# VectorE and ScalarE side work of a fused attention loop moved to other units of the group

## The diff under test

On ScalarE `o_hi_part` goes from behind unit 1 to behind unit 2 of each pair's four. On VectorE `invert` goes from unit 1 (and 5) to unit 2 (and 6), `spread_copy` from units 3 and 7 to units 0 and 4 of the next stretch, `o_scale` from unit 0 to 1, `o_lo_part` from unit 2 to 3 (of four). TensorE's list is the same. The tail behind the loop is written to match.

```diff
@@ ScalarE, attend(g, u)
-                if u % 4 == 1 and not (isinstance(g, int) and g < 2):
+                if u % 4 == 2 and not (isinstance(g, int) and g < 2):
                     o_hi_part(g - 2, u // 4)
@@ VectorE, attend(g, u)
                 nc.vector.tensor_reduce(lift[:, u % 4:u % 4 + 1], nmax[:, u % 4, :], AX.X, ALU.add).then_inc(lifted, 1)
-                if u == 5:
+                if u == 6:
                     invert(g, 0)
-                if u == 1 and not first:
+                if u == 2 and not first:
                     invert(g - 1, 1)
-                if u == 7 and not first:
-                    spread_copy(g - 1, 0)
                 if g >= 2:
-                    if u == 3:
-                        spread_copy(g - 2, 1)
                     if u % 4 == 0:
+                        spread_copy(g - 2, u // 4)
+                    if u % 4 == 1:
                         o_scale(g - 2, u // 4)
-                    if u % 4 == 2:
+                    if u % 4 == 3:
                         o_lo_part(g - 2, u // 4)
@@ VectorE, behind the loop
             invert(G - 1, 1)
-            o_scale(G - 2, 0)
-            o_lo_part(G - 2, 0)
-            for g, pair in ((G - 2, 1), (G - 1, 0), (G - 1, 1)):
-                spread_copy(g, pair)
-                o_scale(g, pair)
-                o_lo_part(g, pair)
+            for g in (G - 2, G - 1):
+                for pair in range(2):
+                    spread_copy(g, pair)
+                    o_scale(g, pair)
+                    o_lo_part(g, pair)
```

## What the kernel has to compute

```python
scores = jnp.einsum('bhqd,bhkd->bhqk', q, k) * scale + attention_mask
attn = jax.nn.softmax(scores.astype(jnp.float32), axis=-1).astype(q.dtype)
out = jnp.einsum('bhqk,bhkd->bhqd', attn, v)
out = out.transpose(0, 2, 1, 3).reshape(B, Q, NUM_HEADS * HEAD_DIM)
return out @ o_proj_w.T
```

## Where the time went without the edit

| | before |
|---|---|
| median of 3 runs | 651.99 us |
| profiled execution, its own time | 652.14 us |
| its span in the trace | 650.3 us |
| PE busy | 599.2 us (92%) |
| DVE busy | 460.5 us (71%) |
| ACT busy | 408.0 us (63%) |
| POOL busy | 261.5 us (40%) |
| first and last start of the 128 mask operations (line 1153) | 299.9 and 491.1 us |

### Profiler output for the unedited kernel

One profiled execution on the slowest core, in us unless ns is written; L12 is line 12 of the kernel. 1 busy time (PEld: TensorE's weight loads), 2 busy tenths in 40 slices (PEclk: granted clock), 3 DMA queues, 4 the chain that ended last, 5 costly groups with the idle time before them and its releaser, 6 DMA issues.

```text
span 650.3 us, 11304 instructions
## 1 busy us (share of the span) xinstructions
PE 599.2 (92%) x2898; PEld 278.8 (43%) x2898; DVE 460.5 (71%) x1083; ACT 408.0 (63%) x1115; POOL 261.5 (40%) x203
## 2 busy tenths in 40 slices
PE   3969999999998999998899999999998999995997
PEld 1434544444443444443344444444444444443443
DVE  4896886676666687887788888888886644567333
ACT  4866434655553577788999999999995443532200
POOL 0390013344520255556877777777773000003000
PEclk9999999999999999999999999999999999995999
DMA  7931102444420279886999999898999656410001
GB/s 209 423 118 64 66 1 82 161 162 161 161 70 27 50 173 216 203 187 121 186 180 191 169 170 170 168 170 170 165 175 237 225 192 235 156 61 0 1 2 66
DMA packets 179602, 93.41 MB, mean 144 GB/s; under 512 B 170344, under 2 KB 170472, under 8 KB 175728
## 3 DMA queue, kind: packets, MB, share of 16 engines
q1 hardware_dynamic: 179568, 93.02, 57.0%
HBM read 50.00 MB, written 1.05 MB: 78 GB/s over the span
## 4 chain that ended last, share of the span: by engine, by line
PE 29%; POOL 26%; issue 25%; DVE 11%; ACT 4%; DMA 2%; POOLq 1%; SPq 0%; DVEq 0%; ACTq 0%
PE bank L1309 25%; POOL arena L483 20%; POOL arena L473 5%; PE bank L1622 1%; DMA arena<-in_stream 1%; PE bank L1656 1%; DVE arena L997 1%; DVE arena L963 1%; DVE arena L1005 1%; DMA arena<-in_ffn_scale 1%; DVE arena L819 1%; DVE arena L883 1%; DVE arena L1056 1%; ACT arena L609 1%; ACT arena L527 1%
## 5 line engine op out<-in xcount | busy, mean ns | idle before, releaser
L1309 PE MATMUL bank<-arena 128*128 128x512 f16 (+1 forms) x2448 | 550.4, 381 | 38.3 <-DVE arena L1134 12.6
L1309 PEld LDWEIGHTS bank<-arena 128*128 128x128 f16 (+1 forms) x2448 | 235.6, 98 | 331.9 <-issue 44.2
L483 POOL TENSOR_TENSOR arena<-arena 128x512 f16<-128x512 f32 x128 | 148.3, 1159 | 46.2 <-ACT arena L726 45.3
L731 ACT ACTIVATE arena<-arena,lift 128x512 f32<-128x512 f32 x128 | 91.8, 717 | 14.2 <-DVE lift L1156 10.0
L809 DVE SCALAR_TENSOR_TENSOR arena<-arena 128x512 f16<-128x512 f32 (+1 forms) x104 | 72.3, 749 | 34.6 <-ACT arena L507 34.6
L1153 DVE CUSTOM_DVE_ANT_0 arena<-bank,arena 128x512 f32<-128x512 f32 x128 | 87.6, 684 | 4.8 <-POOL arena L483 4.1
L507 ACT ACTIVATE arena<-arena 128x512 f16<-128x512 f32 (+1 forms) x104 | 57.6, 616 | 39.7 <-PE bank L1309 34.6
L726 ACT ACTIVATE arena<-arena 128x512 f16<-128x512 f32 x128 | 78.5, 614 | 0.0
L473 POOL TENSOR_TENSOR arena<-arena 128x512 f16<-128x512 f32 x32 | 45.1, 1408 | 70.0 <-DVE arena L1075 70.0
L453 POOL TENSOR_TENSOR arena<-arena 128x1024 f32<-128x1024 f32 x11 | 26.0, 2360 | 48.5 <-ACT arena L609 48.4
L527 ACT ACTIVATE bank<-bank 128x128 f32<-128x128 f32 x128 | 33.8, 264 | 17.0 <-PE bank L1309 16.3
(11 more groups left out here) (150 smaller groups left out, 509.6 us busy)
## 6 DMA issues: line engine op xcount, KB each, us to landing
arena<-in_stream SPq DMA_DIRECT2D x28, 1024.0 KB, 4.9
arena<-in_ffn_scale SPq DMA_DIRECT2D x11, 768.0 KB, 4.7
arena<-in_ffn_int SPq DMA_DIRECT2D x11, 512.0 KB, 3.4
arena<-arena SPq DMA_TRANSPOSE x160, 3.3
arena<-in_stream SPq DMA_DIRECT2D x8, 256.0 KB, 6.2
arena<-in_nat SPq DMA_DIRECT2D x2, 1024.0 KB, 9.8
arena<-in_x SPq DMA_DIRECT2D x1, 1024.0 KB, 7.8
out<-arena SPq DMA_DIRECT2D x4, 256.0 KB, 2.2
```

The source lines that it names most:

```text
L483: nc.gpsimd.tensor_tensor(p_nat[u][:, S2:2 * S2], xn[:, (u + 2) % 4, :], p_nat[u][:, 0:S2], ALU.subtract).then_inc(p_lo, 1)
L731: nc.scalar.activation(xn[:, (u + 2) % 4, :], xn[:, (u + 2) % 4, :], ACT.Exp, bias=lift[:, u % 4:u % 4 + 1], scale=-1.0, accum_out=psum_p[ ...
L1309: mm = nc.tensor.matmul(out_ap, w, m, start=start and n == 0, stop=stop and n == 3 * len(pairs) - 1, skip_group_check=True)
```

## A guess before measuring

A cycle through ScalarE and VectorE was taken to set the pace, no engine being full; rounds growing from 6.19 to about 6.5 us over 28 rounds add 9 us, the tail 0 to 0.8 us: 661.3 us, range 656 to 664.5 us.

## Measured

Change in run time: +1.6%.

The changed kernel took 662.13 us (median of 4 runs, 661.11 to 662.86), against 651.57 us (650.33 to 652.14) for the kernel before on the same chip: a ratio of 1.0161, 95% interval 1.0144 to 1.0176, so 10.6 us slower.

What follows compares the result with a forecast made beforehand.

Steps and rivals of the forecast that it cites:

- ScalarE's wait of 0.33 us: Attention loop: ScalarE awaits the lift of the mask after o_lo_part; the change moves this 0.33 us wait without removing it.
- The strongest way to the other side: Attention loop: VectorE fills its 0.93 us hole, ScalarE gets lifts in time, 28 x 0.33 us go: 643 us; faster 6%.
- The need of TensorE: From o_lo_part's start to mask 1: 0.69 us, 0.17 us, six matmuls at 0.217 us, about 0.19 us: 2.35 us.
- The round: Attention loop, one round per pair of four units: grows from 6.19 to about 6.5 us, mask 1 coming 0.33 us late.
- 28 x 0.33: Attention loop from group 2 on: 28 rounds, mask 1 0.33 us late in each, given as 9 us in all.
- The tail: Behind the loop: one spread_copy more and o_lo_part of the last mask later, adding 0 to 0.8 us.

## Afterwards

### Why the prediction was right

**The main cause, outright.** In each round of the attention loop TensorE waits for `o_lo_part` before the first quarter of the values, and the scores of unit 1 stand behind that quarter in its list. The change puts `o_lo_part` one unit later, so only 2.02 us of VectorE's work are left between its start and the mask of unit 1 (mask 1), and TensorE needs 2.33 to 2.46 us. Mask 1 is late, its exponential is late, and with them the next `o_hi_part` and `o_lo_part`. With the quarter put behind the scores of unit 1 on TensorE, and nothing else altered, the changed kernel took 651.87 us instead of 662.13, as long as the kernel before (ratio 1.0001, 0.9987 to 1.0016).

- **Time.** 661.3 us was forecast, 662.13 measured. The rise is the better test: 9.3 us was forecast, counted from the 651.99 us known then, and 10.6 us measured (662.13 less 651.57). The profiled runs agree on the place: first to last mask 191.2 us before, 201.2 us after, and 159.2 and 159.1 us behind it.
- **ScalarE's wait of 0.33 us for the mask behind `o_lo_part` is moved, not removed.** Right. In the trace after, ScalarE still waits 0.33 us for the lift of the mask behind `o_lo_part`, now that of unit 0, and adds 0.39 to 0.53 us ahead of exponential 1. The strongest way to the other side, 643 us, was that VectorE would fill its hole behind the later mask. The hole did fill, from 0.93 to 0.27 us a round, but filling it gained nothing: VectorE waits there for `o_hi_part`, which moved along.
- **The need of TensorE, from the start of `o_lo_part` to mask 1, 2.35 us.** Right in the rounds where TensorE starts 0.17 us after `o_lo_part` ends: 451.39 - 449.03 = 2.36 us. In the other three of every four rounds it starts 0.15, 0.25 or 0.27 us after, and mask 1 comes at 2.33, 2.44 or 2.46 us, so the mean is 2.40 us. The prediction had read one round only; the trace before has the same four values in the same order.
- **The round, 6.19 to about 6.5 us.** It measured 6.51 to 6.65 us, 6.58 on average, so 0.39 us more and not 0.33. There are 27 steps between the 28 `o_lo_part` of the loop: (501.68 - 323.96) / 27 = 6.58 us after, (490.49 - 323.36) / 27 = 6.19 us before, 10.6 us together, where the prediction had 28 x 0.33 = 9.2 us. At the edges of the loop 0.6 us comes back, hence 10.0 us. The tail was to add 0 to 0.8 us, and added nothing (-0.1 us). That the time came within 0.8 us is in part luck: the rise was forecast 1.3 us short, and it was counted from a median 0.4 us above that of the four runs.
- **What sets the 1.41 us between exponentials.** Left unsaid in the prediction. The timeline before shows no idle time of ScalarE ahead of the exponentials of units 0 and 1, yet they start 0.03 to 0.04 us after their lift is done (437.51 + 0.16 = 437.67 and 437.70, the first two rows below, for one of unit 0). So VectorE set their pace, and the cycle before was 3.43 us from `o_lo_part` (440.96) to mask 1 (444.39), 0.92 us to exponential 1 and 1.84 us to the next `o_lo_part` (the last two rows), 6.19 us. ScalarE's wait of 0.33 us, which the prediction gave as part of the cycle, was not in this sum. With `o_hi_part` and `o_lo_part` put back and only `invert`, `spread_copy` and `o_scale` moved, the exponentials came 1.22 us apart, a round took 5.82 us and the kernel 643.29 us, where 651 to 653 us was expected. So the cycle before had two side operations of VectorE in it, and the change as a whole keeps both between `o_lo_part` and mask 2. This didn't harm the forecast of the full change, whose masks 0, 1 and 2 are each one mask and one side operation apart, as the masks of the cycle were.

```profile
437.51 0.16 DVE L1156 TENSOR_REDUCE lift<-nmax 128x1 f32<-128x2 f32 x1
...
437.70 0.72 ACT L731 ACTIVATE arena<-arena,lift 128x512 f32<-128x512 f32 x1
...
445.31 0.72 ACT L731 ACTIVATE arena<-arena,lift 128x512 f32<-128x512 f32 x1
...
447.15 0.69 DVE L1134 SCALAR_TENSOR_TENSOR arena<-bank,arena 128x512 f16<-128x512 f32 x1 [0.93 <-ACT arena L715]
```

The prediction sized TensorE's work by when its reader starts, six matmuls at 0.217 us and 0.19 us until VectorE starts, and not by the shown end of a matmul. In the changed kernel mask 1 starts 1.50 to 1.51 us after TensorE's first matmul, and the sum gives 1.49 us. Perfetto Trace Analysis, Tensor Engine Instruction, in the Trainium skill says that the end of a matmul in the profile is an estimate from its size, and the semaphore is pushed later. The traces agree: with one of the quarter's three matmuls moved behind the scores of unit 1, the twelve matmuls ahead of mask 2 are shown as 2.76 us and mask 2 starts 2.80 us after their start; and four transposes shown as 0.60 us are followed 0.44 us after their start by the next matmul, so a shown end is not the time at which TensorE goes on.

On the pace a page and the trace partly differ. TensorE: Matmul & The Clock Gate, Back-to-back issue gap, in the Trainium skill gives about 216 ns as the gap of an isolated matmul of 512 columns at the full clock and about 131 ns for a sustained stream. Here, with the granted clock at 1.00 in this stretch (its upper level, 2.4 GHz), twelve in a row took 445.94 - 443.34 = 2.60 us until the transposes behind them started, 0.217 us each. That is the first figure and not the second, and the measured one holds for this kernel.

### What to carry to other kernels

When work of one engine is moved by a slot, ask which waits of the other engines it opens, and what stands behind each wait in their in-order lists: here mask 1 needed only its scores, but a quarter of another product that waits for `o_lo_part` lay ahead of them. Write the cycle as a sum of start-to-start distances that closes to the measured period: in one round of the changed kernel 2.45 us from `o_lo_part` to mask 1, 0.92 to exponential 1, 1.41 to exponential 2 and 1.85 to the next `o_lo_part`, 6.63 us. Side work belongs in the places where its engine would wait anyway, and outside the stretch from the gate to the operation that feeds the gate. A hole that is waited out on another engine's result isn't time to be won by filling it, unless what fills it leaves the cycle.

### What the runs showed that was not expected

- A releaser in the trace can be the wrong one. In 10 of the 27 rounds the late mask 1 was put down to GpSimd, though in the round looked at the cut it needs was done 1.7 us before. The interval from TensorE's start, 1.51 us there against 1.50 us where TensorE is named, tells the true one, and with the first quarter of the values behind the scores of unit 1 those waits were gone.
- TensorE takes 0.27, 0.15, 0.25 and 0.17 us in turn from the end of `o_lo_part` to its first matmul, in the trace before as in the one after. The four values repeat every four rounds, and four rounds are one turn of TensorE's loop in the kernel. What makes the difference was not tried and stays open.
- The two halves of the change don't add up. The move of `invert`, `spread_copy` and `o_scale` alone changed the time by -8.8 us, the move of `o_hi_part` and `o_lo_part` alone by +16.3 us, both together by +10.6 us and not +7.5. By the sums of the rounds each order has another cycle as its longest: one through ScalarE's own steps of 1.22 us in the first (5.82 us a round), one through TensorE and mask 3 in the second (6.84 us), and the one through TensorE and mask 1 in the whole change (6.58 us).
